# A loop over attention heads written out as straight code on all engines

## What was changed

The loop over the first three heads is replaced by a loop of the Python program that builds the kernel. Each engine gets three copies of the head's instructions, and every value that depended on the head's number (semaphore values, addresses in DRAM) is a constant. The order of the work and the inner loops within a head stay as they are.

```diff
-            with eng.Fori(0, HEADS - 1) as hd:
+            for hd in range(HEADS - 1):
                 head(hd, True)
             head(HEADS - 1, False)
             n = after_heads()
```

## What the kernel has to compute

```python
HEADS, HID = 4, 512
h = (x @ W1).reshape(N, HEADS, HID)
e = leaky_relu(as_n[src] + ad_n[dst], 0.2)          # as_n, ad_n: scores per node and head
ex = exp(e - segment_max(e, dst)[dst])
alpha = ex / (segment_sum(ex, dst)[dst] + 1e-16)
h = segment_sum(alpha[:, :, None] * h[src], dst)    # concatenated over heads, + b1
h = elu(h)
out = gat_layer(h, W2, heads=1)                     # h @ W2 sums over all heads' features
...
return layernorm(x + out)                           # then three more graph layers
```

## Baseline

| What | Value |
|---|---|
| Median of 3 runs | 1915.07 us (1913.41 to 1915.64) |
| Profiled execution: its own time, its span | 1908.44 us, 1906.7 us |
| Mean granted TensorE clock | 0.983 of full speed |
| TensorE (PE) busy | 1805.1 us, 95% of the span |
| VectorE (DVE) busy | 1237.5 us, 65% |
| ScalarE (ACT) busy | 776.3 us, 41% |
| GpSimd (POOL) busy | 260.1 us, 14% |

### One profiled run, no edit

How to read it: one execution, slowest core, us unless ns; L and a number is a source line. 1 busy time by engine, 2 the same in 40 slices (tenths; PEclk the granted TensorE clock), 3 DMA queues, 4 the chain that set the end, 5 groups by cost and what they waited for, 6 DMA issues and landing times.

```text
span 1906.7 us, 30415 instructions
## 1 busy us (share of the span) xinstructions
PE 1805.1 (95%) x9905; PEld 1663.8 (87%) x9905; DVE 1237.5 (65%) x2274; ACT 776.3 (41%) x1485; POOL 260.1 (14%) x276
## 2 busy tenths in 40 slices
PE   6999999999999999999799999999999999999996
PEld 5887678988897999888799999699979999999995
DVE  6886769577866867795777357359815687343354
ACT  2334346444544554463455233234412454333221
POOL 1000024103311421240000000003300012000000
PEclk9999999999999999999899999999999999999998
DMA  3554321631271136112233314221102223021032
GB/s 80 168 149 119 90 34 34 145 97 35 71 161 38 39 88 148 36 50 107 90 95 94 100 47 131 70 82 56 33 20 94 66 85 113 8 72 31 26 99 87
DMA packets 107342, 151.83 MB, mean 80 GB/s; under 512 B 48457, under 2 KB 71169, under 8 KB 106455
## 3 DMA queue, kind: packets, MB, share of 16 engines
q1 hardware_dynamic: 98743, 118.91, 21.0%
q0 software_dynamic: 8480, 31.49, 7.5%
HBM read 112.62 MB, written 37.76 MB: 79 GB/s over the span
## 4 chain that ended last, share of the span: by engine, by line
PE 63%; DVE 13%; issue 8%; ACT 3%; DMA 1%; DVEq 1%; ACTq 0%; POOL 0%; SPq 0%; PEldq 0%
PE ps L2328 16%; PE ps L2470 14%; PE ps L2389 10%; PE ps L2192 9%; PE ps L2297 9%; DVE tb L1843 3%; DVE tb L1850 3%; DVE p_tall L1856 2%; PE ps L2174 2%; ACT p_tall L1288 1%; PE ps L2254 1%; DVE ev L1910 1%; DVE ot L1918 1%; PE ps L2152 1%; ACT tb L1282 0%
## 5 line engine op out<-in xcount | busy, mean ns | idle before, releaser
L2389 PE MATMUL ps<-p_tall,h_hi 125*128 125x418 f32 x1500 | 409.0, 360 | 25.9 <-DVE p_tall L1856 15.3
L2389 PEld LDWEIGHTS ps<-p_tall,h_hi 125*128 125x128 f32 x1500 | 278.5, 190 | 44.1 <-DVE p_tall L1856 19.3
L2470 PE MATMUL ps<-h_hi,p_tall 125*125 125x384 f32 (+2 forms) x1200 | 266.9, 342 | 14.8 <-ACT p_tall L1288 6.0
L2389 PE MATMUL ps<-p_tall,h_lo 125*128 125x418 f32 x840 | 273.0, 354 | 0.0
L2470 PEld LDWEIGHTS ps<-h_hi,p_tall 125*125 125x125 f32 (+1 forms) x1200 | 213.9, 187 | 20.2 <-issue 9.4
L2328 PE MATMUL ps<-w_hi,ys_hi 128*125 128x384 f32 x600 | 204.4, 341 | 4.6 <-PE ps L2470 1.8
L1282 ACT ACTIVATE tb<-tb,s 125x418 f32<-125x418 f32 (+1 forms) x224 | 129.4, 585 | 189.5 <-DVE tb L1843 189.3
L2328 PE MATMUL ps<-w_lo,ys_hi 128*125 128x384 f32 x600 | 203.5, 339 | 0.0
L2328 PE MATMUL ps<-w_hi,ys_lo 128*125 128x384 f32 x600 | 202.9, 338 | 0.0
L926 POOL TENSOR_TENSOR acc<-acc,tb 125x418 f32<-125x418 f32 x135 | 166.2, 1231 | 203.1 <-DVE tb L1850 194.3
L2470 PE MATMUL ps<-h_lo,p_tall 125*125 125x384 f32 (+2 forms) x800 | 190.3, 339 | 0.0
(11 more groups left out here) (200 smaller groups left out, 2954.7 us busy)
## 6 DMA issues: line engine op xcount, KB each, us to landing
c_in<-counts_dram SPq DMA_DIRECT2D x180, 102.1 KB
mask_in<-masks_dram SPq DMA_DIRECT2D x60, 305.2 KB
ws<-in_L_gnn_W_dram SPq DMA_DIRECT2D x46, 384.0 KB, 3.8
heads_dram<-add POOLq DMA_DIRECT2D x30, 375.0 KB, 6.1
y_dram<-ev POOLq DMA_DIRECT2D x30, 375.0 KB, 4.3
ev<-y_dram SPq DMA_DIRECT2D x30, 375.0 KB
ev<-in_x_dram SPq DMA_DIRECT2D x20, 375.0 KB
w_rows<-in_L_gnn_W_dram SPq DMA_DIRECT2D x6, 1024.0 KB, 13.2
```

The source lines that it names most:

```text
L2389: last = pe.matmul(ps[:, first_bank(fb, c) + f, 0:TW], h_view((h_hi, h_lo)[a], width)[:, s, f * 128:(f + 1) * 128], (p_hi, p_lo)[b][:, s % ...
L2470: last = pe.matmul(ps[:P, bank + 2 * r + j, 0:w], tile[:, r * P:(r + 1) * P], h[:, j * HALF:j * HALF + w], start=(start and m == 0), stop= ...
```

## Expected

The prediction took TensorE to set the pace, except at seams waiting for VectorE's subtraction. From 1915.1 us it took 8.2 us for the seams and 0.8 us for constants, giving 1906.1 us; it predicted 1906 us, between 1902 and 1910.5 us.

## On the chip

The edit hardly moved the run time (-0.49%).

| | Before | After |
|---|---|---|
| Median | 1914.57 us (1913.03 to 1915.64, 6 runs) | 1905.70 us (1903.57 to 1909.44, 6 runs) |
| Ratio, 95% interval | | 0.9951 (0.9938 to 0.9964) |
| Profiled execution: own time, span | 1908.44 us, 1906.7 us | 1908.22 us, 1906.6 us |

The change made the kernel faster by 0.49%, which is 9.4 us by the ratio (6.9 to 11.9 us, from the interval).

What follows compares the result with a forecast made beforehand.

Steps and rivals of the forecast that it cites:

- All seams should look like the fourth: VectorE's first subtraction (L1856) at the two jumps back: idle times of 4.12 and 4.04 us vanish, 8.2 us less.
- TensorE sets the pace: Inside a head TensorE works back to back, with VectorE, ScalarE and transfers beside it; the seam between heads is the exception.
- since TensorE stands still meanwhile: At the two jumps TensorE has nothing else until VectorE's subtraction is made, so all 8.2 us lie on the path.
- The price was the jump's, not the registers': Seams between heads: entering the loop costs nothing at L1856, so the idle 4.12 and 4.04 us belong to the jump.
- The price as VectorE's: Seams at the two jumps: priced by VectorE's idle time before L1856, 4.12 + 4.04 = 8.2 us.
- Constants instead of register values within the aggregation: From L1856 to the last burst of products: 72.73 us looped, 72.46 us straight; 0.27 us a head, three times 0.8 us.
- The products behind the aggregation: Products after the aggregation keep TensorE full, whatever its waits are compared with; no saving expected there.
- Stalls of straight code: A 7.0 us TensorE wait as before L2174, paid once per copy, would add 21.0 us, giving 1927 us; little weight.

## Review

### Why the prediction was right, and where it was off

**The main cause.** At each of the two jumps back of the loop VectorE stood idle for about 4 us (4.12 and 4.04 us) until the code at the loop's top was there. The aggregation that follows runs at the pace of VectorE and ScalarE, so it began and ended that much later. Straight code shows no such idle time: by the traces the two seams gave 8.32 us and the three heads 9.88 us in all, and the time fell by 9.4 us (6.9 to 11.9). That the distance of the jump counts was shown by putting jumps on VectorE into the straight code: over 1024 no-ops they brought idle times of 4.04 and 3.52 us back, over 8 none, and neither kernel has the loop over heads or its register-valued waits. That the wait is for code is shown by the transfers of instructions: each such gap of VectorE holds one, about 2 us before VectorE goes on, and no seam without a gap has one between L1687 and L1856 (VectorE's last work on a head's products and its first subtraction of the next aggregation). The records don't name the engine that a transfer is for, but when VectorE alone kept the loop, just one was left in each gap. One more run agrees: the loop with all its registers, and with an instruction that asks for the code at the top ahead of time, had no gap at its two jumps, but 3.48 us at its exit, again with a transfer.

The Trainium skill, page "Runtime: NRT & Kernel Launch", section "Instruction fetch mechanics", has this rule: "Branching breaks sequential prefetch", and a taken branch to code outside the window that is held stalls until the code is loaded. The traces agree, with 4.04 and 3.52 us of idle time for the far target and at most 0.16 us more at the seam for the near one.

**"All seams should look like the fourth", the passage from the loop into the head that was straight code already, 8.2 us less: right.** In the straight code L1856 starts 0.61 us after VectorE's last work on the products, as at the fourth head; it was 4.81 and 4.73 us. The difference is 8.32 us.

**"TensorE sets the pace", and the gaps count in full "since TensorE stands still meanwhile": the sum held, this reason did not.** TensorE stood still for only 3.00 and 2.94 us of the two gaps; at first it still multiplied a tile made earlier. Had it set the pace, the seams could have given no more than 5.9 us (an estimate: the sum of these two waits), and they gave 8.32 us. In the kernel before, the chain that ended last runs from each aggregation's start to its last tile, some 73 us a head, through VectorE and ScalarE and never through TensorE. It is TensorE's only in the products behind. So what VectorE lost at the jump was lost in full, for another reason than the prediction gave; that the forecast of the time came out owes something to luck here.

**The price was the jump's, not the registers': right.** With the loop kept and only its code asked for ahead, the two gaps fell from over 4 us to 0.20 and 0.15 us.

**The price as VectorE's: right, but ScalarE stood close behind.** The prediction priced the seam by VectorE's idle time alone and didn't ask which other engine would be next. Written out on VectorE alone, the loop still left 2.42 and 2.22 us, released by ScalarE, whose own gap behind the jump was 2.46 and 2.26 us; written out on all engines but VectorE, it left 4.00 and 3.88 us, and the time stayed (0.9998, 0.9988 to 1.0007). The sum held because the change removed the jumps on all engines.

**Constants instead of register values within the aggregation, 0.27 us a head: right.** From L1856 to the last tile's products, 72.73 us became 72.47 us in the second head. With the loop written out on VectorE alone it was 72.50 us, so the term is VectorE's.

**The products behind the aggregation, said to keep TensorE full, so that "nothing is expected there": this step missed, by a small term.** From the aggregation's last tile to the first product with W2 the second head took 7.08 us and takes 6.83 us. That is some 0.25 us a head, 0.7 us in three, which the sum lacked: TensorE is not full there, and part of the term is its gap before the products for the row of sums (L2373), 0.26 us before and 0.13 us after. With the loop written out on all engines but VectorE it was 6.84 us, so the term doesn't hang on VectorE. The three heads gave 9.88 us by the trace, where 9.0 us were forecast; the measured 9.4 us (6.9 to 11.9) can't tell the two apart.

**Stalls of straight code, which could have cost 21 us: they didn't come.** TensorE's one wait of 7.0 us without a releaser, before L2174, was there before the change and is there once after; the three straight copies brought no such stall.

The Trainium skill, page "Runtime: NRT & Kernel Launch", section "Instruction fetch mechanics", says that straight code is streamed in while the code ahead of it runs, mostly hidden. The trace agrees at the seams, where neither VectorE nor ScalarE was idle without a releaser in straight code, and the two queues that load instructions moved 1.56 MB after the change and 1.42 MB before.

### What to carry to other kernels

The jump back over a long loop body cost idle time on VectorE and on ScalarE here (the other engines weren't measured alone), and what counts is the engine whose first work behind the jump comes last: look at each engine's first instruction after a jump for idle time with no releaser, and compare it with a place where the same work stands in straight code. If such a wait is on the chain, write the loop out on all the engines that stand at it, since the next one takes over: written out on VectorE alone, the trace showed 4.4 us of the 9.9 us. What a stopped engine costs is read from the engine that sets the pace of the stage behind the stop, not from how long TensorE waits. Registers as values of waits cost little: the loop whose jumps had been hidden still took some 0.5 us longer for a head of 172 us than straight code did.

### What was not expected of the hardware

With the code at the loop's top asked for ahead of time, VectorE had a stall at the loop's exit (3.48 us), where straight on had been free before. From 398 to 779 us, through both jumps, the trace of that run has no transfer of instructions at all, where the kernel before has 22; where the code came from stays open. And the two engines differ: ScalarE's gap behind its jump was 2.25 to 2.46 us, VectorE's 3.5 to 4.1 us. The transfers place the difference ahead of the loading: where VectorE didn't jump, ScalarE's transfer began some 0.4 us after its last work; where ScalarE didn't jump, VectorE's began 1.5 to 1.9 us after; both went on about 2 us behind that. Why VectorE's begins so late, and from which distance on a jump costs (between 8 and 1024 instructions), stays open.
